# The experts' ranking and norm moved from VectorE to GpSimd, with work of GpSimd, ScalarE and TensorE moved around it

## The diff under test

- VectorE's ranking of the experts at state 3 goes to GpSimd. It forms the differences of the probabilities once, compares them with zero, and adds the eight terms by halves; ten operations in place of six. GpSimd also makes the experts' norm at state 0 (three operations).
- VectorE then makes the sum of the selected probabilities and its reciprocal at state 4, and ScalarE multiplies by it (two operations) in place of one operation of VectorE.
- GpSimd makes the weighted input of state 8 instead of that of state 6, which ScalarE takes. The edge terms of the convolution move from state 3 to 0, and the copy of the normalised input (xn) from state 5 to 6.
- TensorE takes the stages `ready` and `enter` behind `back` and `tail` at states 1 and 7.

```diff
...
 NORM_FLOOR = 1e-12
 LIFT = 20
-POOL_STATES = (4, 6, 14, 15)
+POOL_STATES = (4, 8, 14, 15)
 
 TAIL_UNITS = ["xeT", "rt", "cT", "wa0", "wa1", "wa2", "wa3", "wb"]
 
 
+RANK_PARTS = 9
 LINKS_IN = 1
 LINKS_BACK = 2
-LINKS_TAIL = 10
+LINKS_TAIL = 2
 
 
         for s in range(S):
             if n:
                 main(s, n, 0)
-            for name in order:
+            for name in order[s] if s in order else order["else"]:
                 stage, step = stages[name]
                 if step:
@@ -248,7 +249,7 @@
         def pairs(half):
             return nx[:, half, 0:SUB * NE * NE].rearrange("p (j e f) -> p j e f", j=SUB, e=NE)
 
-        gt, eq = pairs(0), pairs(1)
+        gap, ahead = pairs(0), pairs(1)
 
         psx = [ctx.enter_context(nc.psum_tensor(f"psx{i}", [P, PAIR, T], f32)) for i in range(BANKS_BX)]
...
@@ -441,7 +444,7 @@
                     norm_again(m)
                 if s == 14 and not is_last(m):
                     norm_again(following(m))
-                if s == 5:
+                if s == 6:
                     copied, scaled = value(count(16, m, -16)), value(count(1, m, 1))
                     pool.wait_ge(ident_ready, 1)
                     pool.wait_ge(xk_copied, copied)
@@ -451,7 +454,7 @@
                                                        rstd[0][:, j:j + 1], ALU.subtract, ALU.mult)
                     last.then_inc(xn_done, 1)
 
-                if s == 3:
+                if s == 0:
 
 
@@ -534,7 +537,53 @@
                     pool.wait_ge(rstd_done[3], scaled)
                     normalise(2, nx, x2[:, m[1]], xe_done)
 
-            drive(pool, ("back", "ready", "enter"), enter, ready, main, back, lambda s, m: None)
+            def tail(s, m):
+                if s == 0:
+                    pool.wait_ge(rstd_done[3], count(1, m, 1))
+                    nc.gpsimd.tensor_tensor(nrm[:, 0, :], mv[2][:, :, 1], rstd[3][:, :], ALU.mult).then_inc(nrm_part, 1)
+                    pool.wait_ge(nrm_part, count(2, m, 1))
+                    nc.gpsimd.tensor_tensor(nrm[:, 1, :], nrm[:, 0, :], rstd[3][:, :], ALU.mult).then_inc(nrm_part, 1)
+                    squared = value(count(2, m, 2))
+                    pool.wait_ge(ident_ready, 1)
+                    pool.wait_ge(nrm_part, squared)
+                    nc.gpsimd.tensor_scalar(nrm[:, 2, :], nrm[:, 1, :], float(DM), NORM_FLOOR * NORM_FLOOR, ALU.mult,
+                                            ALU.max).then_inc(nrm_done, 1)
+                if s == 3:
+
+
+                    if is_first(m):
+                        pool.wait_ge(earlier_ready, 1)
+                    pool.wait_ge(pr_done, count(1, m, 1))
+                    p_j = pr[:, :, :].unsqueeze(2).to_broadcast([P, SUB, NE, NE])
+                    p_e = pr[:, :, :].unsqueeze(3).to_broadcast([P, SUB, NE, NE])
+                    nc.gpsimd.tensor_tensor(gap, p_j, p_e, ALU.subtract).then_inc(rank_part, 1)
+                    differed = value(count(RANK_PARTS, m, 1))
+                    pool.wait_ge(ident_ready, 1)
+                    pool.wait_ge(rank_part, differed)
+                    nc.gpsimd.tensor_scalar(ahead, gap, 0.0, None, ALU.is_equal).then_inc(rank_part, 1)
+                    nc.gpsimd.tensor_scalar(gap, gap, 0.0, None, ALU.is_gt).then_inc(rank_part, 1)
+                    pool.wait_ge(rank_part, count(RANK_PARTS, m, 3))
+                    nc.gpsimd.tensor_tensor(ahead, ahead, earlier[:, :, :].unsqueeze(1).to_broadcast([P, SUB, NE, NE]),
+                                            ALU.mult).then_inc(rank_part, 1)
+                    pool.wait_ge(rank_part, count(RANK_PARTS, m, 4))
+                    nc.gpsimd.tensor_tensor(ahead, ahead, gap, ALU.add).then_inc(rank_part, 1)
+                    pool.wait_ge(rank_part, count(RANK_PARTS, m, 5))
+                    nc.gpsimd.tensor_tensor(ahead[:, :, :, 0:4], ahead[:, :, :, 0:4], ahead[:, :, :, 4:8], ALU.add
+                                            ).then_inc(rank_part, 1)
+                    pool.wait_ge(rank_part, count(RANK_PARTS, m, 6))
+                    nc.gpsimd.tensor_tensor(ahead[:, :, :, 0:2], ahead[:, :, :, 0:2], ahead[:, :, :, 2:4], ALU.add
+                                            ).then_inc(rank_part, 1)
+                    pool.wait_ge(rank_part, count(RANK_PARTS, m, 7))
+                    nc.gpsimd.tensor_tensor(rank[:, :, :], ahead[:, :, :, 0], ahead[:, :, :, 1], ALU.add
+                                            ).then_inc(rank_part, 1)
+                    ranked = value(count(RANK_PARTS, m, 8))
+                    pool.wait_ge(ident_ready, 1)
+                    pool.wait_ge(rank_part, ranked)
+                    nc.gpsimd.tensor_scalar(rank[:, :, :], rank[:, :, :], 1.5, None, ALU.is_lt).then_inc(rank_part, 1)
+                    pool.wait_ge(rank_part, count(RANK_PARTS, m, 9))
+                    nc.gpsimd.tensor_tensor(psel[:, :, :], rank[:, :, :], pr[:, :, :], ALU.mult).then_inc(psel_done, 1)
+
+            drive(pool, {"else": ("back", "tail", "ready", "enter")}, enter, ready, main, back, tail)
 
         @block.scalar
@@ -757,12 +806,18 @@
                 if s == 3:
                     act.wait_ge(lgm_done, count(1, m, 1))
                     nc.scalar.activation(pr[:, :, :], lgm[:, :, :], ACT.Exp).then_inc(pr_done, 1)
+                if s == 4:
+                    act.wait_ge(filled_tail, count(len(TAIL_UNITS), m, 0))
+                    act.wait_ge(rden_done, count(1, m, 1))
+                    for j in range(SUB):
+                        last = nc.scalar.activation(cw[:, j, :], psel[:, j, :], ACT.Copy, scale=rden[:, j:j + 1])
+                    last.then_inc(cw_done, 1)
                 if s == 5:
                     act.wait_ge(filled_tail, tail_fill("cT", m))
                     act.wait_ge(cw_stored, count(16, m, 0))
                     nc.scalar.activation(cT[:, :], pst[0:NE, 0, :], ACT.Copy).then_inc(cT_done, 1)
 
-            drive(act, ("tail", "back", "ready", "enter"), enter, ready, main, back, tail)
+            drive(act, {"else": ("tail", "back", "ready", "enter")}, enter, ready, main, back, tail)
 
         @block.vector
@@ -889,15 +944,6 @@
 
             def tail(s, m):
                 b = m[1]
-                if s == 0:
-
-                    dve.wait_ge(rstd_done[3], count(1, m, 1))
-                    link("tail", m, nc.vector.scalar_tensor_tensor(out=nrm[:, 0, :], in0=mv[2][:, :, 1],
-                                                                   scalar=float(DM), in1=rstd[3][:, :], op0=ALU.mult,
-                                                                   op1=ALU.mult))
-                    link("tail", m, nc.vector.tensor_tensor(nrm[:, 1, :], nrm[:, 0, :], rstd[3][:, :], ALU.mult))
-                    nc.vector.tensor_scalar(nrm[:, 2, :], nrm[:, 1, :], NORM_FLOOR * NORM_FLOOR, None, ALU.max
-                                            ).then_inc(nrm_done, 1)
                 if s == 2:
                     dve.wait_ge(filled_tail, tail_fill("rt", m))
                     dve.wait_ge(rn_done, count(1, m, 1))
@@ -909,28 +955,10 @@
                     link("tail", m, nc.vector.reduce_max(mx[:, :], lg[:, :, :], X))
                     nc.vector.tensor_tensor(lgm[:, :, :], lg[:, :, :], mx[:, :].unsqueeze(2).to_broadcast([P, SUB, NE]),
                                             ALU.subtract).then_inc(lgm_done, 1)
-                if s == 3:
-                    dve.wait_ge(pr_done, count(1, m, 1))
-
-                    p_j = pr[:, :, :].unsqueeze(2).to_broadcast([P, SUB, NE, NE])
-                    p_e = pr[:, :, :].unsqueeze(3).to_broadcast([P, SUB, NE, NE])
-                    nc.vector.tensor_tensor(gt, p_j, p_e, ALU.is_gt)
-                    link("tail", m, nc.vector.tensor_tensor(eq, p_j, p_e, ALU.is_equal))
-                    if is_first(m):
-                        dve.wait_ge(earlier_ready, 1)
-                    link("tail", m, nc.vector.tensor_tensor(eq, eq,
-                                                            earlier[:, :, :].unsqueeze(1).to_broadcast([P, SUB, NE, NE]),
-                                                            ALU.mult))
-                    link("tail", m, nc.vector.tensor_tensor(gt, gt, eq, ALU.add))
-                    link("tail", m, nc.vector.reduce_sum(rank[:, :, :], gt, X))
-                    link("tail", m, nc.vector.scalar_tensor_tensor(out=psel[:, :, :], in0=rank[:, :, :], scalar=1.5,
-                                                                   in1=pr[:, :, :], op0=ALU.is_lt, op1=ALU.mult))
+                if s == 4:
+                    dve.wait_ge(psel_done, count(1, m, 1))
                     link("tail", m, nc.vector.reduce_sum(den[:, :], psel[:, :, :], X))
-                    link("tail", m, nc.vector.reciprocal(rden[:, :], den[:, :]))
-
-                    dve.wait_ge(filled_tail, count(len(TAIL_UNITS), m, 0))
```

(12 more changed lines are left out.)

## What the kernel has to compute

```python
def _mamba(u, ...):                                   # u: (2, 2048, 256)
    xm, z = jnp.split(u @ in_proj_w.T, 2, axis=-1)    # 512 each
    xc = _silu(causal_conv(xm, 4 taps) + conv_b)
    dt, Bm, Cm = jnp.split(xc @ x_proj_w.T, [128, 144], axis=-1)
    dt = softplus(dt @ dt_proj_w.T + dt_proj_b)
    def step(h, t):                                   # h: (2, 512, 16)
        h = h * jnp.exp(dt_t[..., None] * A) + dt_t[..., None] * B_t[:, None, :] * x_t[..., None]
        return (h, jnp.einsum('bds,bs->bd', h, C_t))
    y = (ys + xc * D_skip) * silu(z)
    return y @ out_proj_w.T
# one layer
a = _layernorm(x)
og = a + _mamba(_layernorm(a) * ln1_w + ln1_b, ...)
hid, gate = jnp.split((_layernorm(og) * ln2_w + ln2_b) @ ff_proj_w.T, 2, axis=-1)
x = x + og + (silu(gate) * hid) @ ff_out_w.T
# experts
x_e = _layernorm(x)
norm = jnp.maximum(jnp.linalg.norm(x_e, axis=-1, keepdims=True), 1e-12)
weights = softmax(x_e / norm @ router_w)              # 8 per token
rw, selected = jax.lax.top_k(weights, 2)
combine = rw / rw.sum(), at the selected experts, else 0
x = x + sum(combine[:, e, None] * (x_e @ Wa[e] @ Wb[e]) for e in range(8))
```

## Baseline

| | |
|---|---|
| time, median of 3 runs | 1455.16 us (1446.94 to 1461.23) |
| the profiled execution's own time | 1449.82 us |
| its span | 1448.1 us |
| granted TensorE clock, mean | 0.958 |
| TensorE matmul busy | 1258.2 us (87%) |
| VectorE busy | 1036.0 us (72%) |
| ScalarE busy | 1055.0 us (73%) |
| GpSimd busy | 1028.1 us (71%) |
| chain that ended last | PE 65%, DVE 15%, ACT 9%, issue 8%, POOL 1% |

### Profiler output for the unedited kernel

How to read it: one execution, slowest core, us unless ns; L and a number is a source line. 1 busy time by engine, 2 the same in 40 slices (tenths; PEclk the granted TensorE clock), 3 DMA queues, 4 the chain that set the end, 5 groups by cost and what they waited for, 6 DMA issues and landing times.

```text
span 1448.1 us, 24160 instructions
## 1 busy us (share of the span) xinstructions
PE 1258.2 (87%) x7680; PEld 1072.7 (74%) x7680; DVE 1036.0 (72%) x1925; ACT 1055.0 (73%) x2505; POOL 1028.1 (71%) x618
## 2 busy tenths in 40 slices
PE   4576888989989898998989899898989989998986
PEld 2265777777878787787878778786877878887864
DVE  1267778787786877869687876868687786978622
ACT  2499897868777886877778786778779787877310
POOL 2269797877768687777868787687877777786510
PEclk8688999999999999999999999999999999999988
DMA  2211112101120211112111111211111111111001
GB/s 88 119 38 37 45 37 74 38 30 74 45 74 24 74 38 45 61 45 74 38 61 38 44 59 47 74 41 56 38 45 64 39 67 45 67 45 59 15 30 44
DMA packets 29225, 75.09 MB, mean 52 GB/s; under 512 B 3104, under 2 KB 15776, under 8 KB 26528
## 3 DMA queue, kind: packets, MB, share of 16 engines
q1 hardware_dynamic: 29088, 73.41, 14.8%
HBM read 64.61 MB, written 4.59 MB: 48 GB/s over the span
## 4 chain that ended last, share of the span: by engine, by line
PE 65%; DVE 15%; ACT 9%; issue 8%; POOL 1%; DMA 1%; DVEq 1%; ACTq 0%; POOLq 0%; SPq 0%
PE psy L1100 10%; PE psx L1081 10%; PE psb L969 8%; PE pst L975 8%; PE psb L975 7%; PE pst L969 6%; DVE h L856 5%; PE psf L969 5%; DVE acc L832 3%; PE psf L1051 2%; PE psf L1001 2%; PE psf L1057 2%; ACT dA L687 2%; ACT bxT L675 2%; DVE nx L918 2%
## 5 line engine op out<-in xcount | busy, mean ns | idle before, releaser
L515 POOL TENSOR_TENSOR hC<-h,bC 128x1024 f32<-128x1024 f32 x256 | 606.8, 2372 | 234.7 <-DVE h L856 185.2
L856 DVE TENSOR_TENSOR_SCAN h<-dA,state,psx 128x256 f32<-128x256 f32 x1024 | 680.2, 726 | 102.0 <-PE psx L1081 90.6
L687 ACT ACTIVATE dA<-dt,neg_a 128x256 f32<-128x256 f32 x1024 | 433.7, 497 | 0.0
L1081 PE MATMUL psx<-ident,bxT 128*128 128x128 f32 x2048 | 309.4, 277 | 59.0 <-DVE h L856 52.9
L1081 PEld LDWEIGHTS psx<-ident,bxT 128*128 128x128 f32 x2048 | 246.1, 144 | 98.4 <-DVE h L856 38.0
L675 ACT ACTIVATE bxT<-uTs,BT 128x512 f32<-128x512 f32 x384 | 253.8, 714 | 86.0 <-PE psx L1081 82.5
L1100 PE MATMUL psy<-ident,hC 128*128 128x128 f32 x2048 | 267.2, 274 | 1.1 <-POOL hC L515 1.1
L1100 PEld LDWEIGHTS psy<-ident,hC 128*128 128x128 f32 x2048 | 234.9, 142 | 5.5 <-POOL hC L515 1.3
L499 POOL TENSOR_TENSOR bxT<-uTs,BT 128x1024 f32<-128x1024 f32 x64 | 122.2, 1910 | 27.1 <-PE psx L1081 27.1
L969 PE MATMUL psb<-nT,w_ff_sb 128*128 128x256 f32 x512 | 125.7, 388 | 13.3 <-ACT yg L700 12.4
L969 PE MATMUL pst<-eT,w_a_sb 128*128 128x256 f32 x512 | 128.5, 396 | 8.9 <-DVE cbc L939 8.4
(11 more groups left out here) (117 smaller groups left out, 1606.2 us busy)
## 6 DMA issues: line engine op xcount, KB each, us to landing
bC<-bc_scratch SPq DMA_DIRECT2D x64, 512.0 KB, 3.9
cbc<-cw_scratch SPq DMA_DIRECT2D x16, 1024.0 KB, 4.6
xf<-in_x SPq DMA_DIRECT2D x16, 256.0 KB, 4.8
xk<-xn SPq DMA_DIRECT2D x16, 256.0 KB, 4.2
xb<-in_x SPq DMA_DIRECT2D x16, 256.0 KB, 4.2
out<-x SPq DMA_DIRECT2D x16, 256.0 KB, 2.2
w_in_sb<-in_w_in SPq DMA_DIRECT2D x1, 1024.0 KB, 5.2
w_ff_sb<-in_w_ff SPq DMA_DIRECT2D x1, 1024.0 KB, 5.9
```

The costliest lines, as they stand in the source:

```text
L515: nc.gpsimd.tensor_tensor(hC[:, s % RC], h[:, ring(s)], bC[:, g % RINGG, s % G:s % G + 1, :].to_broadcast([P, NJ, T]), ALU.mult).then_inc( ...
L687: last = nc.scalar.activation(dA[:, s % RA, j, :], dt[:, n[1], j, :], ACT.Exp, scale=neg_a[:, j, s:s + 1])
L856: last = nc.vector.tensor_tensor_scan(h[:, r, j, :], dA[:, s % RA, j, :], psx[bx_bank(fill)][:, k, :], state[:, b, j, s:s + 1], ALU.mult, ...
L1081: last = nc.tensor.transpose(psx[bx_bank(fill)][:, k, j * P:(j + 1) * P], bxT[:, ring(s), j, c:c + P], ident[:, :])
```

## A guess before measuring

TensorE, 87% busy, was taken to bound the kernel through its waits in each step's first half. Gains of 1.7 + 0.8 + 0.9 = 3.4 us, less a third, 2.3 us times 16 steps: 1455 - 37 = 1418 us, range 1388 to 1448.

## Timing with the edit

New time over old: 0.9648, so faster.

The change makes the kernel faster: 1402.78 us (median of 4 runs, 1402.01 to 1407.84) against 1455.96 us of the kernel before in the same runs. The ratio is 0.9648, with a 95% interval of 0.9595 to 0.9702. The profiled execution has a span of 1401.2 us, against 1448.1.

What follows compares the result with a forecast made beforehand.

Steps and rivals of the forecast that it cites:

- the ranking's departure: VectorE between two scans: freed of 5.2 us of ranking, it gets about 1.9 us back, half taken: 0.9 us a step.
- the move of state 6: ScalarE's queue beside the scans: taking over state 6 from GpSimd was counted as a cost of 1.3 us.
- The late fills: TensorE at states 1 and 7: other work fills its waits for step sizes and convolution, 1.7 and 0.8 us a step.
- The estimate of the selection: GpSimd's ten ranking operations at 0.46 us each sum to 3.5 us, with nine hand-overs 4.5 us, ready at 740.7.
- The third taken off for other waits: Whole step: a third of the 3.4 us gain is lost where other waits step in, leaving 2.3 us.
- the 3.4 us that were counted ahead of that discount: Whole step: 1.7 + 0.8 + 0.9 us gained from three TensorE waits, before any loss to other waits.

## Looking back

### Why the prediction was right, and where it was not

The forecast was 1418 us (1388 to 1448), faster. Measured were 1402.8 us: the direction and the range hold, the gain is 53 us where 37 were forecast. Several of its steps held, and one did not.

**The main cause.** The kernel is faster because GpSimd's product for state 6 is out of the ranking's way, and because two late fills (at states 1 and 7 TensorE takes the stages `back` and `tail` first) put ready matmuls into two waits of TensorE. With GpSimd's moves (state 8 in place of 6, edge terms, copy) and the fills alone, and the ranking and norm still on VectorE, the kernel ran at 0.9602 of the time before (0.9542 to 0.9662); the whole change at 0.9648. The product is in the way on either engine. With the ranking on VectorE it runs beside the second comparison and blocks it. With the ranking on GpSimd it stands ahead of it in the queue: the whole change with only the moves taken back ran at 0.9929, and VectorE waited 4.7 us a step for the selection in place of 3.4. The largest part of the diff, the ranking on GpSimd, brought nothing: the mean of eleven steps is 79.01 us without it and 79.02 with it, and over the whole kernel it costs some 9 us (without the fills 1436.88 us with it and 1428.25 us without, side by side).

**The step that failed: what the ranking's departure is worth, and what the move of state 6 costs.** The prediction took the 5.2 us of the ranking on VectorE as its work, credited its departure with 0.9 us a step, and counted ScalarE's 1.3 us for state 6 as a cost. Ranking and moves together did bring 1.4 us a step at the full clock (82.35 to 80.99), so the size was not far off, but by luck: the moves alone bring 1.7 us, and the departure on top takes 0.4 us away. For 2.6 us of the 5.2 were waiting inside two instructions. In the kernel before, the first comparison ran from 735.17 to 736.39 and GpSimd's product beside it ended at 736.24; the second ran from 736.31 to 738.29, and GpSimd's next, the product for state 6, ended at 738.14. With nothing but GpSimd's work moved (the product of state 8 in place of that of state 6, the edge terms and the copy elsewhere), the second comparison took 0.28 us in the mean instead of 1.77, a step 1.74 us less at the full clock, and the kernel 0.9890 of its time. What the prediction had as a cost was a gain. The late fills alone shifted GpSimd's instructions too: the two comparisons together took 2.82 us in the mean before, 1.89 with the fills alone, 1.34 with the moves alone and 0.71 with both. The Trainium skill, page "SBUF — State Buffer", section "Who interferes with whom", says that a VectorE instruction with two SBUF inputs contends with a GpSimd instruction that reads SBUF, and that the order of issue decides which of the two is blocked. The trace agrees: GpSimd's instructions had begun first, at 733.86 and 736.20, and both comparisons ended 0.15 us after them.

**Why the departure itself gives nothing.** The selection takes GpSimd 4.4 us, and VectorE (for the sum) and ScalarE (for the weights) wait for it in their queues. With the moves and fills made, TensorE's wait of 1.53 us for the scans, seen with the ranking on VectorE, goes, and one of 1.45 us for ScalarE's copy takes its place; the output projection starts at the same point, 24.4 us after the last addition to the output. At the end of the kernel the copy and the weights come later: TensorE waits 5.7 us for the copy in one of the last stretches, where it waited 0.7 us with the ranking on VectorE.

**The estimate of the selection held.** 4.5 us were worked out from two GpSimd instructions of other sizes, 4.42 measured. The two comparisons with zero were dearer than estimated, 0.55 and 0.53 us in place of 0.46.

**The late fills held, nearly.** Forecast were 1.7 us a step for the one at state 1 and 0.8 for the one at state 7. Between steps at the full clock, the fill at state 1 brought 1.4 us (80.99 to 79.55) and that at state 7 brought 0.8 (79.55 to 78.76). The second took 23.5 us from the wait of the gate matmuls and gave 15 us back as a wait for VectorE's product (7.5 to 22.4): that wait's total of 29.8 us would have promised 1.9 us a step.

**The third taken off for other waits was wrong, and the clock was missing.** At the full clock the step got 3.6 us shorter, near the 3.4 us that were counted ahead of that discount; of these 3.4, the 0.9 us had another source, as said. The rest of the 4.5 us by which the mean step got shorter, some 0.9 us, is TensorE's clock. In the kernel before, TensorE stood idle for 2.80 us ahead of 741.77; in the stretch from there to 745.60 the granted clock was 0.56, most of it at 1.2 GHz in place of 2.4, and eight matmuls that take 1.89 us at the full clock took 3.58:

```profile
741.77:745.60 3.83, 3.83 (x12) 3.17 (x13) 3.78 (x6) 0.00 (x0) 3.52 (x2) 0.56 0.08 32
...
742.27 3.58 PE L969 MATMUL psf<-uT,w_in_sb 128*128 128x256 f32 x8
```

Six of eleven steps had such a stretch, each with 1.5 to 1.9 us more busy time; after the change none has one. Late fills alone left seven and the moves alone five, both together none. So the two gains are more than their sum: 2.03 and 1.77 us in the mean step alone, 4.54 us together, while at the full clock they are a little less than it (2.14 and 1.74, together 3.71). That is part of why the ratio of the two, 0.9602, is lower than their product, 0.977; the 0.7 us a step make about half of the difference. In which step the clock falls is not the same with each kernel, and the runs don't say what decides it; that shorter waits make it rarer is read from these counts and not shown apart. The Trainium skill, page "TensorE: Matmul & The Clock Gate", section "HAM oscillation — how this bites in real kernels", describes idle gaps between groups of matmuls after which the next group starts at the lower clock; the trace shows that at 741.77. But with ranking and fills and no moves, one such gap of 2.88 us was followed by matmuls at the full clock, and ten steps of that kernel had the lower clock.

**What stays open.** The ranking's move was not run alone, only beside the moves, the fills, or both. The moves were run as one; that the state's move carries them is read from the comparison's length, and edge terms and copy were not run apart. The norm's move was not run apart from the ranking's.

### What to carry to other kernels

Before small work is moved off an engine because it takes long, look whether it is the work or a block: an instruction that takes several times as long as its twin of the same size, and ends with an instruction of the engine beside it, may be cured by moving that neighbour, as it was here (1.77 to 0.28 us). A wait's total can promise more than filling it gives (1.9 us a step promised, 0.8 measured); look which wait stands behind it and count the difference. When TensorE is nearly full (87% here), short waits removed can pay a second time through its clock; in this kernel two gains together were more than their sum. And time the end of a pipeline by itself: two kernels with equal steps differed by 9.6 us there.

### What the runs showed of the hardware

The block between VectorE and GpSimd lengthened the smallest instruction most. VectorE's first norm operation, on 2 elements, took 0.13 us in one step of the kernel before and 1.35 us in another, where GpSimd's product of 2.36 us ran from 468.87; the two ended 0.02 us apart. In the changed kernel the block came up at another place: the correction of the step sizes at state 8, 1.30 us before, lies beside a product of GpSimd now. It does so too with the late fills alone (2482 ns in the mean), and not with the moves alone (1398), so the fills brought it there:

```profile
494.63 2.37 POOL L518 TENSOR_TENSOR hC<-h,bC 128x1024 f32<-128x1024 f32 x1
...
495.43 2.65 DVE L895 SCALAR_TENSOR_TENSOR sp_l<-sp_l,ln_one,sp_e 128x1024 f32<-128x1024 f32 x1
```

GpSimd's ends at 497.00, VectorE's 1.1 us after it; over 16 steps the instruction's busy time grew by 17 us (22.5 to 39.8) for the same work. That is most of why VectorE's busy time fell by 64 us and not by the 87 us of instructions that left it.

The ranking's small GpSimd instructions took 0.22 us for 16 elements and 0.40 to 0.46 for 128 with two inputs, where a product of 1024 takes 2.37, with some 0.1 to 0.2 us between two that depend on each other.
